# Graph attention in two layers: another order of the first loads

**Profile.** The page is one execution under the profiler, slowest core; times in us unless marked ns, Lnnn a source line. Parts: engine busy times, 40 slices in busy tenths (PEclk is TensorE's granted clock), DMA queues, the critical chain, the costliest instruction groups (busy, mean ns, idle before and its releaser), DMA issues.

```text
span 497.2 us, 20648 instructions; the slowest of 8 cores (493.9 to 497.2 us)
## 1 busy us (share of the span) xinstructions
PE 462.7 (93%) x9314; PEld 416.5 (84%) x9314; DVE 413.7 (83%) x761; ACT 383.9 (77%) x531; POOL 213.8 (43%) x281
## 2 busy tenths in 40 slices
PE   8998999999999699999999999999999999998970
PEld 2676988989969598998999998898898999987970
DVE  0258558759998999888999996999999899799894
ACT  2529777988678958998997877998888699898413
POOL 0007322244233728554446443565337457544113
PEclk9999899999999899999999999999999999887685
DMA  8999331120050000000000000000000012000004
GB/s 237 314 338 313 106 86 45 45 88 3 3 165 10 1 4 1 3 3 4 3 3 3 3 3 3 4 3 3 3 3 3 3 44 81 24 33 3 3 3 169
DMA packets 9622, 26.93 MB, mean 54 GB/s; under 512 B 1216, under 2 KB 1344, under 8 KB 9408
## 3 DMA queue, kind: packets, MB, share of 16 engines
q1 hardware_dynamic: 8672, 24.42, 15.1%
q10 hardware_dynamic: 864, 1.22, 0.8%
HBM read 21.43 MB, written 4.19 MB: 52 GB/s over the span
## 4 chain that ended last, share of the span: by engine, by line
PE 60%; DVE 20%; ACT 13%; issue 3%; DMA 2%; POOL 1%; ACTq 0%; POOLq 0%
PE acc L1017 35%; ACT neg L483 8%; PE wide L1053 7%; DVE neg L772 5%; PE wide L1040 5%; DVE pos L781 4%; PE wide L1106 3%; PE misc L1040 3%; DVE xs L853 2%; DMA neg<-in_W0T 2%; PE s_ps L987 2%; DVE y_parts L787 2%; PE acc L1053 1%; DVE sums L797 1%; ACT xs L584 1%
## 5 line engine op out<-in xcount | busy, mean ns | idle before, releaser
L483 ACT ACTIVATE neg<-s_ps,d_steep 128x1024 fp8e4<-128x1024 f32 x254 | 269.1, 1129 | 33.6 <-PE s_ps L987 33.4
L1017 PE MATMUL acc<-y_parts,neg 128*128 128x65 f16 x4384 | 192.8, 196 | 0.0
L1017 PE MATMUL acc<-y_parts,pos 128*128 128x65 f16 x3808 | 169.4, 196 | 6.4 <-DVE pos L781 4.1
L1017 PEld LDWEIGHTS acc<-y_parts,neg 128*128 128x128 fp8e4 x4384 | 167.7, 100 | 0.0
L1017 PEld LDWEIGHTS acc<-y_parts,pos 128*128 128x128 fp8e4 x3808 | 149.4, 99 | 20.9 <-DVE pos L781 4.8
L423 POOL TENSOR_TENSOR y<-h_ones,uvpq 128x260 f32<-128x260 f32 x128 | 113.1, 906 | 50.6 <-DVE y_parts L787 30.3
L772 DVE TENSOR_TENSOR neg<-neg,mask 128x512 int32<-128x512 int32 x128 | 104.8, 822 | 28.8 <-ACT neg L483 28.5
L431 POOL TENSOR_TENSOR y_parts<-y,y_parts 128x260 f16<-128x260 f32 x64 | 56.1, 897 | 140.8 <-ACT y_parts L491 140.8
L781 DVE TENSOR_TENSOR pos<-neg,mask 128x512 int32<-128x512 int32 x119 | 89.7, 774 | 0.1
L797 DVE TENSOR_TENSOR sums<-acc,uvpq 128x390 f32<-128x390 f32 (+1 forms) x97 | 48.7, 505 | 9.5 <-PE acc L1017 9.4
L491 ACT ACTIVATE y_parts<-y 128x520 f16<-128x520 f32 x64 | 43.2, 675 | 0.3 <-POOL y L423 0.2
(11 more groups left out here) (132 smaller groups left out, 449.7 us busy)
## 6 DMA issues: line engine op xcount, KB each, us to landing
adj_rows<-in_adjT SPq DMA_DIRECT2D x16, 512.0 KB, 12.1
xs<-in_x SPq DMA_DIRECT2D x8, 512.0 KB, 8.6
out_x<-xs SPq DMA_DIRECT2D x8, 512.0 KB, 2.8
xT<-in_xT SPq DMA_DIRECT2D x4, 512.0 KB, 11.3
xs<-in_xT SPq DMA_DIRECT2D x4, 512.0 KB, 15.3
weight_high<-in_W_high SPq DMA_DIRECT2D x2, 512.0 KB, 18.3
adj_rows<-in_W1T SPq DMA_DIRECT2D x1, 1024.0 KB, 4.9
weight_low<-in_W_low ACTq DMA_DIRECT2D x1, 544.0 KB, 12.8
```

Source lines behind the costliest of these rows:

```text
L483: nc.scalar.activation(neg[G % 2][:, t, :], s_ps[:, :], ACT.Relu, bias=d_steep[graph(u)][:, t, h:h + 1], scale=STEEP, saturate=False).then ...
L1017: last = nc.tensor.matmul(acc[bank % ACCS][:, at:at + KD], edge, y_parts[G % 2][:, k, t, part], start=(t == 0 and x == 0 and part == 0), s ...
```

**Timings so far.**

| | before |
|---|---|
| time, median of 2 runs | 510.12 us (510.10 to 510.14) |
| profiled execution, its own time | 499.07 us |
| its span on the slowest core | 497.2 us (cores 493.9 to 497.2) |
| TensorE busy | 462.7 us (93%) |
| VectorE busy | 413.7 us (83%) |
| ScalarE busy | 383.9 us (77%) |
| GpSimd busy | 213.8 us (43%) |
| HBM read | 21.43 MB |

**Task.**

```python
def layer(x, adj, W, a_src, a_dst, b):
    h = (x @ W).reshape(N, 8, 64)
    s, d = einsum(h, a_src) + b, einsum(h, a_dst)     # one number per node and head
    e = leaky_relu(s[:, None] + d[None, :], 0.2)      # for each head
    att = softmax(where(adj > 0, e, -inf), axis=-1)
    return layernorm(x + [relu](att @ h))             # relu in layer 0 alone
```

**Modification.** The first loads of SyncE's queue come in another order: each pair of x is followed by one adjacency tile, where before all four pairs came first and four adjacency tiles behind them. With `PAIRS = 4` and `ADJ_BUFS = 4` the same eight loads are issued. Loads before and after these eight keep their place.

```diff
             sp.dma_start(W_turned[0][:, 0:2, :], W0T[:, 0:2, :]).then_inc(turned_loaded[0], 16)
             for k in range(PAIRS):
                 load_xT(0, k)
-            for t in range(ADJ_BUFS):
-                load_adj(0, t)
+                load_adj(0, k)
             sp.dma_start(weight_high[0][:, :, :], W0_high).then_inc(high_loaded[0], 16)
             sp.dma_start(select[:, :, :].bitcast(mybir.dt.uint16), select_in).then_inc(select_loaded, 16)
             for t in range(ADJ_BUFS, T):
```

**Effect.** Run time stayed within half a per cent, up by 0.29%.

The changed kernel took 512.03 us (median of 31 runs) against 509.9 us before (median of 29): a ratio of 1.0029, 95% interval 1.0019 to 1.0040, about 1.5 us slower.

The account below looks back on a forecast made before the run. TensorE was taken to bound the stretch the change touches, to 35.52 us; with slack for every moved x pair the change added zero, at most 0.2 us of small steps moving, giving 510.0 us, range 508.8 to 511.3.

Parts of the forecast that it names:

- zero on the path: Loads of x pairs 1 to 3: moving them to later places in the queue adds no time to TensorE's chain.
- The chain of waits: Start of the kernel: from W0T through the score weights to the first projection at 15.40 us, then TensorE until 35.52 us.
- nothing in that chain waits for an x tile or a mask: TensorE's path up to 35.52 us: no wait for the reordered loads or the masks, leaving only a question of slack.
- I take the queue's landing times as slots: SyncE's first loads: x pairs and adjacency tiles are 512 KB each; pairs 1 to 3 take slots three, five and seven.
- At least 2 us of slack each: x pairs 1, 2, 3: landing before 17.4, at 19.7 and 22.4 us, wanted at about 19.4, 23.7 and 27.9.
- masks which come earlier gain nothing: VectorE's mask stage: ending earlier saves nothing, as the guard's maximum is done at 34.91 us, 0.6 us ahead of TensorE.
- The named way to lose: Mixed transfers land so much slower that x pair 3 comes after 27.9 us; another 3 us on top gives 513 us.
- the sum: Slack of the moved x pairs against their landing times: zero on the path, at most 0.2 us of small steps behind it.

**Why the prediction was wrong.**

The forecast was no change, 510.0 us with a range of 508.8 to 511.3; measured were 512.03 us, and 1.0029 of the time before (interval 1.0019 to 1.0040). Within 2% was right, "zero on the path" was not.

The main cause: in the new order the lower projection weights (`weight_low`), which the diff does not touch and which come on ScalarE's queue over the same DMA engines, land later, 14.4 ± 0.2 us after their issue against 13.6 ± 0.2 (16 cores each, one trace on each of two chips; ± is the standard error). TensorE then stands idle for longer ahead of its first projections (from the start of its work on the score weights to the first projection 1.95 ± 0.16 us, against 1.30 ± 0.11) and runs some of them at half the clock on more of the cores (10 of 12 against 6 of 14, of those with a mean granted clock of at least 0.95 over their span; mostly 1.7 us each). From the first projection to the guard (the bound on the scores that follows the projections) TensorE waited for nothing on 31 of these 32 cores, and 0.4 us on the other, so both delays reach the guard: it came 2.0 us later in the mean of the eight cores, from one trace of each kernel (38.84 against 36.86 us), and the part behind it was unchanged (458.6 against 459.0 us).

Why the weights land later is shown less well. With x pairs and adjacency tiles in turn the DMA engines moved 277 and 291 GB/s between 10 and 14 us instead of about 320, though they were as busy. With each x pair stored as one contiguous block the rate came back (325 and 313), but the weights still landed 14.2 ± 0.1 us after their issue. By these runs the slower rate explains the late landing in part at best.

Step by step:

- The chain of waits "starts with the transposed weights (W0T)", and "nothing in that chain waits for an x tile or a mask". The second half is true and was not enough; the first is the step that failed first. It was read from core 3, the slowest core of the profiled execution, and it was true there: ScalarE's copy of the score weights waited for TensorE. On the other seven cores that copy waited for the transfer of `weight_low`, and in the changed kernel it did so on all eight. The waits of the kernel before, core 2, from 10 to 20 us:

```profile
ACT weight_low L535 <- DMA weight_low<-in_W_low: 1.4, 1, 1.4
...
PE wide L1053 <- ACT weight_low L535: 1.2, 1, 1.2
```

  So a load that the diff does not touch stood on the path of seven cores; the slack was worked out for x alone, and a later landing of this load was put at nothing. With the same weights issued early, behind the first pair of x, TensorE's wait fell to 0.79 us on every core in either order.
- "I take the queue's landing times as slots", so that a load of the same size lands when its place in the queue says. This failed too. The mask made from the last of the eight loads came at 26.1 us against 24.6 in the mean of two executions each. Storing x pair by pair in the changed kernel brought it to 24.5: the slots depend on which reads alternate. Why such a mix moves more slowly was not tried.
- "At least 2 us of slack each" for the x pairs held: TensorE waited for none on any core; "so zero on the path" did not follow. That masks which come earlier gain nothing held as well, though the last masks came later and not earlier (the eighth at 34.7 us against 33.3 in the mean of the same eight cores). With the weights loaded early the new order and the old one differed by 0.1 ± 0.2 us, on cores at the lower clock.
- The named way to lose (slow mixed transfers, so a late pair 3, 513 us) had the transfers right and the victim wrong: it was the weights on the other queue.
- The clock was not in the sum. Among cores otherwise at full clock it turned a start later by 1.2 us into 2.0 us at the guard, and on a second chip one later by 0.4 us into 1.1.

How a slower SyncE queue can delay a load of ScalarE's shows in the packets that the two queues moved between 6 and 10 us on core 2 of the changed kernel (q1 is SyncE's, q10 ScalarE's; packets, MB, share):

```profile
q1 hardware_dynamic: 201, 0.72, 57.9%
q10 hardware_dynamic: 200, 0.53, 35.5%
```

They go one for one, so a packet that takes longer in one queue probably holds up the other. The Trainium skill, "DMA: Bandwidth & Descriptors", section "Queues, rings and completion order", says that each engine takes turns between the queues that have work, packet by packet; the trace agrees, 201 to 200. Between 10 and 14 us, in the mean of eight cores, the two queues moved 210 and 210 packets before, 184 and 187 with the change, and 211 and 210 with the change and x stored pair by pair.

What stays open: why the weights still land late with x stored pair by pair, and whether that layout gives back time (496.7 ± 0.2 us against 496.9 ± 0.3 in the change and 495.9 ± 0.2 before, cores at full clock on one chip). And the gain of early weights by itself could not be resolved (0.3 ± 0.3 us at the lower clock), so no run has won back the loss by undoing its cause alone.

**What to carry to other kernels.**

Ahead of reordering loads, ask on every core, not only the slowest, which transfer the first long stretch of work waits for, on all queues: here it was a load that the diff did not touch. Landing times are not slots that any load of the same size can take; here, what alternated in a queue changed its rate. An idle stretch of TensorE at the start can cost twice, here 1.2 us by its length and 0.8 us by the clock behind it.

**What the runs showed of the hardware.**

- Alternating 512 KB reads made of 4 KB pieces 16 KB apart with contiguous 512 KB reads ran at 289 to 293 GB/s per core between 20 and 26 us, with the DMA engines busy throughout; with both kinds contiguous it was 327 to 335 GB/s, and with the strided loads all ahead of the contiguous ones, so that none of them was left in this stretch, 327 to 329 GB/s. The Trainium skill, "DMA: Bandwidth & Descriptors", section "Latency and other measured facts", has HBM copies slowed by a row pitch of a large power of two (207 GB/s at a pitch of 512 KiB, 103 at 4 MiB, 214 with that pitch padded by 4 KiB), and advises a padded pitch or a contiguous layout. The contiguous layout gave the rate back here, at a pitch of 16 KiB; that the same mechanism is at work no run here shows.
- After 2.1 us of idle TensorE on core 2 of the changed kernel the first projections ran at a granted clock of 0.50 from 18 to 22 us, matmuls of 393 ns taking up to 793. In four traces, two of the kernel before and two of the changed one, the eight cores that idled least just ahead of the first projections (0.41 to 0.66 us, counting cores with a mean granted clock of at least 0.95) kept a granted clock of 1.00 through them; of the other eighteen (0.96 to 2.54 us) sixteen ran part of them at the lower clock. Two did not, after 1.19 and 2.06 us, so the length of that stretch alone does not decide it.
